# Counts through a ring of five PSUM banks, with the lane numbers read from SBUF

### Which function is being tuned?

```python
all_feat = jnp.concatenate([x[dst], x[src], edge_attr, u_per_node[dst]], axis=-1)
msg = jax.nn.relu(all_feat @ W1 + b1)
agg = jax.ops.segment_sum(msg, dst, num_segments=x.shape[0])
x = _layernorm(x + jax.nn.relu(jnp.concatenate([x, agg, u_per_node], axis=-1) @ W2 + b2))
...
def _egnn_conv(x, src, dst, edge_attr_emb_src, W, b, bias, n_nodes):
    h = x @ W + b
    msg = h[src] + edge_attr_emb_src
    agg = jax.ops.segment_sum(msg, dst, num_segments=n_nodes) + h
    return jax.nn.relu(agg) + bias
```

### Which lines change?

The two products of a window pair (halves `h` of the partitions) had a bank each, and four windows filled two banks, with one signal for eight products. Now one bank holds the four products of one half, the banks 2 to 6 are used in turn, and each bank has one signal. The four products of one half come one after the other, where the halves alternated before. Bank 6 held a copy of the lane numbers, from which L1310 read; it now reads them from `along` in SBUF, as it does the codes. The number of products, copies and compares and their shapes are as before.

```diff
+BANKS = 5
+CYCLE_UNITS = 4 * PAIR_BATCHES
...
-        along_ps = psum[:, 6, 0:P]
...
             def build_batches(c, j):
                 for d in range(2):
-                    n = j * 2 + d
-                    s = (c - 1) * (2 * CYCLE) + n
-                    pe.wait_ge(hot_made, s + 1)
+                    pe.wait_ge(hot_made, (c - 1) * (2 * CYCLE) + (j * 2 + d) + 1)
                     for b in range(2):
-                        r = s * 2 + b
-                        bank = 2 + 2 * b
-                        wait(pe, kept, r * 2 - 2)
-                        pe.nop(nofuse=True)
-                        for e in range(BATCH):
-                            for h in range(2):
-                                at = slice(h * HALF, (h + 1) * HALF)
-                                one = mm(psum[:, bank + h, e * NB:(e + 1) * NB], hot_lo[at, d, b * BATCH + e, :],
+                        for h in range(2):
+                            n = j * 8 + d * 4 + b * 2 + h
+                            r = (c - 1) * CYCLE_UNITS + n
+                            if n >= BANKS:
+                                pe.wait_ge(kept, r - BANKS + 1)
+                            elif n < CYCLE_UNITS % BANKS and not (isinstance(c, int) and c == 1):
+                                pe.wait_ge(kept, r - CYCLE_UNITS % BANKS + 1)
+                            pe.nop(nofuse=True)
+                            at = slice(h * HALF, (h + 1) * HALF)
+                            for e in range(BATCH):
+                                one = mm(psum[:, 2 + n % BANKS, e * NB:(e + 1) * NB], hot_lo[at, d, b * BATCH + e, :],
                                          hot_hi[at, d, b * BATCH + e, :], start=True, stop=True)
-                        one.then_inc(built, 1)
+                            one.then_inc(built, 1)
                     over_turn_at(c, j, d)
...
             def keep_batches(c, j):
...
+                for n in range(j * 8, j * 8 + 8):
+                    at, h = n // 2, n % 2
...
+                    act.wait_ge(built, (c - 1) * CYCLE_UNITS + n + 1)
+                    copy(stage[:, h2, h, :, column:column + BATCH],
+                         psum[:, 2 + n % BANKS, 0:BATCH * NB].rearrange("p (e n) -> p n e", n=NB)).then_inc(kept, 1)
...
-            link(V.tensor_copy(along_ps, along[:, :]))
...
             def make_hot(c, j, d):
                 s = (c - 1) * (2 * CYCLE) + (j * 2 + d)
-                wait(dve, built, s * 2 - 2)
+                wait(dve, built, s * 4 - 4)
                 h2 = j // (CYCLE // 2)
                 j0 = (j % (CYCLE // 2) * 2 + d) * HOT
-                for to, lanes, n, of in ((hot_lo, along_ps, P, 0), (hot_hi, psum[:, 6, 1:NB + 1], NB, 1)):
+                for to, lanes, n, of in ((hot_lo, along[:, :], P, 0), (hot_hi, along[:, 1:NB + 1], NB, 1)):
```

More of the change, by code:

```diff
@@ L1053, in keep_batches @@
             def keep_batches(c, j):
[L1054 to L1065, removed]
+                for n in range(j * 8, j * 8 + 8):
+                    at, h = n // 2, n % 2
+                    h2, column = at // PAIR_BATCHES, at % PAIR_BATCHES * BATCH
+                    if column == 0 and h == 0 and not (isinstance(c, int) and c == 1):
+                        act.wait_ge(adj_out[h2], c * 32 - 32)
+                    act.wait_ge(built, (c - 1) * CYCLE_UNITS + n + 1)
+                    copy(stage[:, h2, h, :, column:column + BATCH],
+                         psum[:, 2 + n % BANKS, 0:BATCH * NB].rearrange("p (e n) -> p n e", n=NB)).then_inc(kept, 1)
             for g in range(AP_ // 2):
```

### What does the profiler show before the change?

One profiled execution on the slowest core, in us unless ns is written; L12 is line 12 of the kernel. 1 busy time (PEld: TensorE's weight loads), 2 busy tenths in 40 slices (PEclk: granted clock), 3 DMA queues, 4 the chain that ended last, 5 costly groups with the idle time before them and its releaser, 6 DMA issues. The chain is left out here.

```text
span 9045.8 us, 160268 instructions
## 1 busy us (share of the span) xinstructions
PE 5649.3 (62%) x57275; PEld 4788.5 (53%) x57275; DVE 4637.2 (51%) x6183; ACT 2093.1 (23%) x5280; POOL 4134.4 (46%) x3983
## 2 busy tenths in 40 slices
PE   2145545454454454454454444477899999999997
PEld 2023333333333333333333333367899999999997
DVE  2157767676776677677677776488201112001113
ACT  0023333343333333343333333000000000000001
POOL 4776665666666566666666666444000111001111
PEclk9976565666666666666666666555899999999998
DMA  4136565566556556665655665644799999899997
GB/s 110 44 113 193 186 209 191 186 197 212 186 189 211 190 190 197 200 194 187 214 188 188 207 197 186 180 153 150 285 379 370 382 382 383 348 381 364 381 382 264
DMA packets 952327, 2113.90 MB, mean 234 GB/s; under 512 B 666096, under 2 KB 756166, under 8 KB 857278
## 3 DMA queue, kind: packets, MB, share of 16 engines
q1 hardware_dynamic: 792888, 1844.91, 55.1%
q0 software_dynamic: 137664, 259.86, 11.7%
q10 hardware_dynamic: 21696, 8.08, 0.5%
HBM read 1457.70 MB, written 654.73 MB: 234 GB/s over the span
## 5 line engine op out<-in xcount | busy, mean ns | idle before, releaser
L659 POOL DMA_INDIRECT arena<-b_tab,arena x3125 | 3216.5, 1029 | 1820.9 <-issue 951.0
L1310 DVE TENSOR_TENSOR edge_area<-psum,arena 128x1024 bf16<-128x1024 f32 x2368 | 2481.8, 1089 | 256.1 <-PE psum L801 243.3
L1064 ACT CAST arena<-psum 128x392 bf16<-128x392 f32 x4736 | 1920.9, 506 | 2573.2 <-PE psum L801 2499.9
L936 PE MATMUL psum<-arena 128*128 128x192 bf16 x29008 | 2448.6, 247 | 30.8 <-DMA arena<-adj 22.2
L936 PEld LDWEIGHTS psum<-arena 128*128 128x128 bf16 x29008 | 2402.4, 98 | 39.7 <-issue 36.6
L784 PE MATMUL psum<-w_edge,arena 96*128 96x288 f32 x1250 | 637.7, 604 | 2432.0 <-DVE arena L1301 2431.9
L784 PEld LDWEIGHTS psum<-w_edge,arena 96*128 96x128 f32 x1250 | 259.6, 259 | 2509.0 <-issue 2508.9
L801 PE MATMUL psum<-edge_area 64*128 64x98 bf16 x18944 | 1241.1, 247 | 471.3 <-ACT arena L1064 462.9
L721 POOL DMA_INDIRECT arena<-a_carry,a_carried x196 | 184.8, 943 | 2404.3 <-DVE arena L1496 1373.2
L801 PEld LDWEIGHTS psum<-edge_area 64*128 64x128 bf16 x18944 | 798.6, 113 | 723.9 <-issue 706.8
L1462 DVE TENSOR_REDUCE arena<-psum 128x64 f32<-128x192 f32 x296 | 104.1, 352 | 1699.5 <-PE psum L936 1113.3
(11 more groups left out here) (249 smaller groups left out, 3743.4 us busy)
## 6 DMA issues: line engine op xcount, KB each, us to landing
arena<-adj SPq DMA_DIRECT2D x592, 1568.0 KB, 8.7
adj<-arena SPq DMA_DIRECT2D x148, 3136.0 KB, 15.5
q_tab<-arena SPq DMA_DIRECT2D x312, 480.0 KB, 3.4
edge_area<-q_tab SPq DMA_DIRECT2D x117, 768.0 KB, 21.3
arena<-in_edge_t_steps SPq DMA_DIRECT2D x312, 192.0 KB, 4.4
over_area<-q_tab SPq DMA_DIRECT2D x78, 768.0 KB, 21.3
arena<-b_tab,arena POOLq DMA_INDIRECT x3125
over_area<-m_cont SPq DMA_DIRECT2D x196, 48.0 KB
```

The source lines that it names most:

```text
L659: nc.gpsimd.indirect_dma_start(rows[:, us, k, S - 1 - s, :], None, b_tab[:, :], bass.IndirectOffsetOnAxis(ap=index[:, us, 1 - k, s:s + 1], ...
L936: one = mm(psum[:, h, 0:3 * F], ring[:, r, n, :], xs[l][:, k, :], start=(k == 0 and not own), stop=(k == NB - 1))
L1064: copy(stage[:, h2, h, :, column:column + BATCH], psum[:, 2 + 2 * b + h, 0:BATCH * NB].rearrange("p (e n) -> p n e", n=NB)).then_inc(kept, 1)
L1310: one = V.tensor_tensor(to[:, d, :, :], over(lanes, [P, HOT, n], 1), over(code, [P, HOT, n], 2), ALU.is_equal)
```

### How long did it take before?

| | |
|---|---|
| median of 3 runs | 9063.55 us (9063.16 to 9064.62) |
| the profiled execution | 9047.57 us, its span 9045.8 us |
| busy share: TensorE, VectorE, ScalarE, GpSimd | 62%, 51%, 23%, 46% |
| L1310 VectorE, one-hots, x2368 | 2481.8 us busy; idle before 256.1, of it 243.3 for L801 |
| L801 TensorE, products, x18944 | 1241.1 us busy; idle before 471.3, of it 462.9 for ScalarE's copies |
| L1064 ScalarE, copies, x4736 | 1920.9 us busy, 506 ns each |
| L659 GpSimd, gathers, x3125 | 3216.5 us busy, 1029 ns each |

### What was predicted before the run?

VectorE with its waits was taken to pace the adjacency-building stage, 135 us a cycle. A net 8 us a cycle over 37 cycles, about +300 us, led to 9,380 us, range 9,040 to 9,900.

### Did it help?

Run time stayed within half a per cent, up by 0.46%.

The changed kernel took 9097.19 us (median of 10 runs, 9078.7 to 9131.58) beside 9059.97 us for the kernel before (10 runs). The ratio is 1.0046, with a 95% interval of 1.0032 to 1.006. The forecast had the right side and a change over eight times too large: it added 316 us to the 9063.55 us of before, where 37 us came. The time lies inside its range of 9,040 to 9,900 us, near the low end.

A forecast was written before the change was run, and what follows sets the result against it.

The forecast's parts named there:

- the one-hots themselves keep their length: At L1310 on VectorE: reading both operands from SBUF hardly changes its duration, 1,216 ns from PSUM, 1.21 us from SBUF alone.
- its lower figure: GpSimd's gathers beside L1310: losing a third of its 67 us a cycle costs 22 us more a cycle.
- How much slack pays for it: Adjacency-building stage: GpSimd has some 20 us a cycle to spare, its index-load wait being 23 us a cycle.
- the 8 us a cycle: Adjacency-building stage: net slowdown taken between the one-third and 60% loss cases, times 37 cycles, about +300 us.
- the 60% that one long gather showed: GpSimd beside L1310: upper loss case, 40 us a cycle, taking the cycle to about 155 us.
- the long gather: At L1315 and its three followers, all from SBUF: one GpSimd gather took 3.22 us, standing until they were done.
- the mean over 600 us: GpSimd's gathers averaged 999 ns; about 29 us lost over 21 groups of 4.06 us, a third of their time.
- the ring would be worth little: TensorE's banks: starting a bank sooner gains under 50 us in all, since VectorE, not TensorE, paces the stage.
- such products overlap less: TensorE's products that stay in one half of the partitions might even overlap less; no size given.

### Why the direction was right and the size was not

- **The main cause.** Reading the lane numbers from SBUF makes VectorE's one-hots an operation with both inputs in SBUF, and GpSimd's gathers that fall beside it are held. With that part alone the kernel took 9105.62 us against 9057.74 us of the kernel before, run beside it (ratio 1.0053, interval 1.004 to 1.0065), and the gathers took 1323 ns in the mean, before 1029 ns. GpSimd had 868.3 us of idle time that paid for nearly all of it. The forecast named this, from a gather of 3.22 us beside four operations that read SBUF alone, and from 0.94 us beside a one-hot that read PSUM. The Trainium skill, "SBUF — State Buffer", section "Who interferes with whom", says that a VectorE operation with two SBUF inputs contends with a GpSimd instruction that reads SBUF; the trace agrees for the gathers, 0.94 us of which became 1.89 us beside such a pair of one-hots.
- **That the one-hots themselves keep their length: right.** They take 1092 ns, before 1089 ns.
- **How much GpSimd loses: right at its lower figure.** The forecast worked out that a third of the one-hots' time would be lost, 22 us a cycle. Measured were 922.7 us in 37 cycles, 25 us a cycle, 37% of the one-hots' 2488.4 us.
- **How much slack pays for it: right, and then not used.** GpSimd waited 868.3 us for index loads before, 23 us a cycle. In the changed kernel it waits 4.5 us. The two nearly cancel: 922.7 - 863.8 = 59 us, and the span grew by 42.4 us. So nearly all of the slower gathers' time went into time in which GpSimd had stood idle.
- **The step that failed: the 8 us a cycle by which GpSimd's loss was to exceed its slack.** The forecast said that the loss at a third of the one-hots' time "just eats its slack", and then took 8 us a cycle more, 300 us in all, as a middle way to the 60% that one long gather showed (8 x 37 is 296 us; 9,380 us stands 316 us above 9063.55 us). With some 20 us of slack, that is a loss of 28 us a cycle, 42% of the one-hots' 67 us. Measured were 25 us lost and 23 us of slack used, so the excess was 1.6 us a cycle (59 us in 37): a term that is the small difference of two large ones was five times too large, though each of the two was off by some 3 us only. With its own lower figure the sum would have been close to zero.
- **Why the long gather was a bad witness.** The median gather of the changed kernel takes 945 ns (before 944), and the loss sits in the minority that is held: 1,302 of 3,125 gathers took over 1.0 us, before 174. A held gather mostly ends with the pair of one-hots in which it was issued, and its own 0.94 us pass meanwhile. So a pair of 2.10 us can lengthen one gather by 1.04 us at most, half of its length (an estimate: 2.10 less 0.94, less 0.05 us at the start and 0.07 us at the end), where the four operations of 4.06 us lengthened one by 2.28 us. A gather that was already running when the pair began is hardly ever held (12 of 620). Shorter stretches lose a smaller share, and the mean over 600 us was the better witness.
- **A thing the sum left out.** VectorE's new wait for gathered rows, 58.8 to 448.2 us, mostly did not add to the old ones. The waits for the window loads and the `m_cont` loads shrank beside it, 668.4 to 447.8 us and 553.3 to 441.6 us. That these loads land while VectorE stands for the rows explains it, but it is a reading of the totals; no run separates the waits.
- **The slack is used up: shown.** One more gather a step, some 750 us of GpSimd's time (an estimate: 608 of 1.24 us), made the kernel before 164 us slower and the changed one 724 us.
- **That the ring would be worth little: right.** With the ring alone (four banks, lanes in PSUM) the kernel took 9068.49 us, ratio 1.0011 (1.0003 to 1.002). TensorE's wait for the copies went from 462.9 to 157.3 us and no time came of it, so those waits were not on the path that sets the end. Under 50 us of gain was allowed for; the loss of 11 us was not. VectorE waited 27 us more for the products, in an execution with a lower granted clock (0.717 against 0.743); whether this wait makes the loss, and whether it comes from the order of the products, half by half, wasn't tried apart. The forecast's guess that such products overlap less fits the trace of the full change: the time in which TensorE had anything running rose from 5649.3 to 5956.2 us, while the busy times of its lines, added up, stayed (6329 and 6323 us). In the full change the ring adds nothing that can be measured: 9097.19 us with it, 9105.62 us without, in spreads of 53 and 37 us.

### What carries over to other kernels?

Before you add load to an engine that isn't the pace-setter, add up its idle time in that stage, and compare the two sums before you take their difference as a price. Load that was about covered by that sum was cheap here and not free (922.7 us of slower gathers cost 37 us, some 750 us of extra ones 164 us); load beyond it cost nearly in full (724 of some 750 us). Size contention from the mean of many instructions and not from the longest row, and look at which of two instructions starts first. A constant copied to PSUM can have a use that no dependency shows: here it kept VectorE off what GpSimd's gathers need. A faster hand-over between two engines brought nothing here, where its wait was not on the path that sets the end.

### What did the runs show of the hardware?

- Gathers issued by GpSimd are held while VectorE computes with both inputs in SBUF: mean 1029 to 1323 ns with the second input moved there, and nothing else changed. With the lane numbers back in PSUM it was 1031 ns.
- Which gather is held is decided by who starts first. In the changed kernel 1,116 of the 1,121 gathers that were issued 0.05 us or more into a pair of one-hots took over 1.0 us, and 900 ended within 0.1 us before the end of the pair; of the 620 that were running when a pair started, 12 took over 1.0 us. With the lane numbers alone it was 1,111 of 1,121 and 8 of 729; before the change 20 of 1,821 issued inside a pair. The Trainium skill, "SBUF — State Buffer", section "Who interferes with whom", says that the order of issue, and not the shape of the operation, decides who blocks; for the gathers the trace agrees.
- Only the gathers were seen to wait. VectorE's one-hots took 1092 ns in the mean, before 1089 ns; and the first operation of a pair took 1214 ns where a GpSimd gather was running at its start (746 pairs) and 1221 ns where none was (438).
- Over the stage the loss was 37% of the one-hots' time (922.7 of 2488.4 us).
- Halving the work per signal and going from four banks to a ring of five took 428.5 us off TensorE's wait for the copies. The time in which TensorE had anything running rose from 5649.3 to 5956.2 us; with the lane numbers alone it was 5732.0 us at nearly the same granted clock (0.736 against 0.738), so most of the rise is the ring's. The products' own busy time did not rise with it (1241.1 and 1175.1 us): what rose is the time in which they run beside nothing else.
